# Top-32 attention: the mask product, the sign of the maximum and the place of the marks

**Profiler page.** One profiled execution on the slowest core, in us unless ns is written; L12 is line 12 of the kernel. 1 busy time (PEld: TensorE's weight loads), 2 busy tenths in 40 slices (PEclk: granted clock), 3 DMA queues, 4 the chain that ended last, 5 costly groups with the idle time before them and its releaser, 6 DMA issues. The chain is left out here.

```text
span 7695.9 us, 184897 instructions
## 1 busy us (share of the span) xinstructions
PE 6409.5 (83%) x72996; PEld 4332.5 (56%) x72996; DVE 5431.6 (71%) x12958; ACT 3653.4 (47%) x7743; POOL 1914.4 (25%) x3776
## 2 busy tenths in 40 slices
PE   1886799999999999996666458899996989999692
PEld 0453466666666666664445334577774667777471
DVE  6777577777777777777995448777777768777742
ACT  1333355555555555554443232366664456666320
POOL 0221233333333333331331310000000652000146
PEclk9888799999999999997676779899997999999796
DMA  1000000000000000000001000000001320000232
GB/s 41 2 2 2 18 2 2 2 2 3 2 2 2 2 2 3 2 2 4 1 1 46 4 1 4 12 1 1 1 1 45 78 68 18 1 1 1 65 95 83
DMA packets 92962, 121.33 MB, mean 16 GB/s; under 512 B 16308, under 2 KB 61752, under 8 KB 91800
## 3 DMA queue, kind: packets, MB, share of 16 engines
q1 hardware_dynamic: 74872, 74.60, 3.1%
q0 software_dynamic: 17280, 35.42, 2.0%
HBM read 71.31 MB, written 38.80 MB: 14 GB/s over the span
## 5 line engine op out<-in xcount | busy, mean ns | idle before, releaser
L823 DVE TENSOR_REDUCE ga_max<-ps 128x8 f32<-128x1024 f32 (+1 forms) x1152 | 1348.2, 1212 | 270.7 <-PE ps L621 254.2
L766 ACT ACTIVATE nx_all<-ps 128x1024 f32<-128x1024 f32 (+1 forms) x1152 | 1123.7, 1021 | 609.6 <-PE ps L654 603.3
L842 DVE TENSOR_TENSOR ga_turned<-ps,cols 128x512 bf16<-128x512 bf16 x576 | 398.3, 692 | 554.9 <-PE ps L628 554.9
L621 PE MATMUL ps<-ga_k,nx_all 32*128 32x128 f32 (+1 forms) x18432 | 692.3, 287 | 23.1 <-issue 22.1
L643 PE MATMUL ps<-nx_all,ga_k 32*128 32x512 f32 (+1 forms) x4608 | 666.0, 648 | 3.0 <-DVE ga_max L823 3.0
L548 POOL TENSOR_TENSOR nx_all<-ga_q,cols 128x512 f32<-128x512 f32 x576 | 587.3, 1041 | 297.2 <-ACT ga_q L773 297.2
L621 PEld LDWEIGHTS ps<-ga_k,nx_all 32*128 32x128 f32 x18432 | 585.2, 190 | 114.8 <-issue 68.3
L675 PE MATMUL ps<-nx_all,ga_v 128*18 128x128 f32 (+1 forms) x18432 | 635.2, 280 | 5.2 <-ACT nx_all L766 5.2
L760 ACT COPY ga_raw<-ps 128x256 f32<-128x256 f32 x576 | 214.7, 373 | 890.4 <-PE ps L683 886.5
L1189 DVE TENSOR_REDUCE wa_sums<-wa_p 128x4 f32<-128x480 f32 x512 | 332.4, 649 | 354.9 <-ACT wa_p L1131 354.9
L1131 ACT ACTIVATE wa_p<-ps,wa_max 128x120 f32<-128x120 f32 x2048 | 547.4, 395 | 2.8 <-DVE wa_max L1181 2.7
(11 more groups left out here) (470 smaller groups left out, 13261.4 us busy)
## 6 DMA issues: line engine op xcount, KB each, us to landing
answered_in_order<-nx_all SPq DMA_DIRECT2D x39, 256.0 KB, 2.0
cv_h<-conv_rows SPq DMA_DIRECT2D x8, 1024.0 KB, 5.6
kept_rows<-nx_all SPq DMA_DIRECT2D x2, 4096.0 KB, 17.4
answered<-nx_all SPq DMA_DIRECT2D x32, 256.0 KB, 2.0
answered_early<-nx_all SPq DMA_DIRECT2D x28, 256.0 KB, 2.5
wa_w<-in_a_w SPq DMA_DIRECT2D x2, 2048.0 KB
nxT_all<-in_m_w SPq DMA_DIRECT2D x2, 2048.0 KB, 19.2
out<-x_all SPq DMA_DIRECT2D x8, 512.0 KB, 3.2
```

The costliest lines, as they stand in the source:

```text
L621: mm = pe.matmul(k.ps[:, SS + rg, j * nk:(j + 1) * nk], qm[rows, e % 2, j, t * P:(t + 1) * P], k_sb[rows, e % 2, t * nk:(t + 1) * nk], sta ...
L766: act.activation(pT[0:nk, s % 2, 8 * half:8 * half + 8, :].rearrange("p h n -> p (h n)"), k.ps[0:nk, at:at + 2, :].rearrange("p a n -> p ( ...
L823: dve.tensor_reduce(negmax[:, s % 2, 8 * half:8 * half + 8].rearrange("p (a h) -> p a h", a=2), k.ps[:, SS + 2 * half:SS + 2 * half + 2, 0 ...
L842: dve.tensor_tensor(turned[:, s % 2, :, :], bc(k.ps[:, SO, 256:320].bitcast(BF).unsqueeze(1), [P, 4, P]), bc(k.cols[:, 8:12].unsqueeze(2), ...
```

**Old kernel.**

| quantity | value |
|---|---|
| median of 3 runs | 7686.88 us (7679.88 to 7689.89) |
| profiled execution | 7697.77 us, span 7695.9 us |
| mean granted TensorE clock | 0.91 |
| busy over the span: PE, DVE, ACT, POOL | 83%, 71%, 47%, 25% |
| 3870 to 3940 us (70 us of this layer): PE, DVE, ACT, POOL | 43.29, 69.28, 31.49, 23.20 us |
| granted TensorE clock in that stretch | 0.71 |

**Reference program.**

```python
scores = jnp.where(vision_mask[:, None, None, :], scores, -jnp.inf)
topv, topi = jax.lax.top_k(scores, K_TOP)          # K_TOP = 32
...
c_t = c_t * text_mask[..., None]
...
scale_in, shift_in = jnp.split(c_t @ W_film_in + b_film_in, 2, axis=-1)
```

**Modification.** The text mask's product with the inverted sums moves from VectorE to GpSimd (in the last round it stays on VectorE), the negation of the maximum moves from VectorE to ScalarE, and ScalarE makes the marks of a round ahead of that round's sums instead of ahead of the next round's exponentials.

```diff
--- before.py
+++ after.py
@@ -2525,14 +2525,16 @@
         q_ps, k_ps, v_ps = (k.sig(f"{n}_made", 1, G) for n in "qkv")
         q_in, k_in, v_in = (k.sig(f"{n}_in_sbuf", 1, G) for n in "qkv")
         s_ps = k.sig("scores_made", 1, G)
-        CH = 6
+        CH = 5
         chain = k.sig("dve_step", CH, G)
         marked = k.sig("max_found", H, G)
         found = k.sig("tops_found", 1, G)
         searched = k.sig("all_marked", 1, G)
         ex = k.sig("exp_done", 1, G)
         summed = k.sig("probs_summed", 1, G)
-        inverted = k.sig("sums_inverted", 2, G)
+        inverted = k.sig("sums_inverted", 1, G)
+        factors = k.sig("scores_masked", 1, G)
+        negated = k.sig("max_clipped", 1, G)
         ones_in = k.sig("marks_in_sbuf", 1, G - 1)
         kept = k.sig("probs_kept", 1, G)
         scaled = k.sig("probs_scaled", 1, G)
@@ -2575,8 +2577,12 @@
                         pool.tensor_tensor(carry[:, 3 * g:3 * g + 1], k.cols[:, 0:1], k.cols[:, 0:1], ALU.mult)
                         pool.tensor_tensor(wk[:, b], wk[:, b], sm[:, :, :], ALU.mult).then_inc(kept.sem, 1)
                         pool.wait_ge(kept.sem, kept.upto(1, g))
-                        pool.wait_ge(inverted.sem, inverted.upto(2, g))
+                        pool.wait_ge(inverted.sem, inverted.upto(1, g))
                         pool.tensor_tensor(carry[:, 3 * g:3 * g + 1], k.cols[:, 0:1], k.cols[:, 0:1], ALU.mult)
+                        r2 = rec[:, b].rearrange("p (h t) -> p h t", h=H)
+                        pool.tensor_tensor(r2, r2, bc(tm[:, g * TG:(g + 1) * TG].unsqueeze(1), [P, H, TG]),
+                                           ALU.mult).then_inc(factors.sem, 1)
+                        pool.wait_ge(factors.sem, factors.upto(1, g))
                         pool.tensor_tensor(wk[:, b], wk[:, b], bc(rec[:, b].unsqueeze(2), [P, W, NK]),
                                            ALU.mult).then_inc(scaled.sem, 1)
                     pool.wait_ge(f_in.sem, f_in.upto(1, g))
@@ -2700,6 +2706,9 @@
                     b = g % 2
                     if g:
                         act.wait_ge(kept.sem, kept.upto(1, g - 1))
+                    act.wait_ge(chain.sem, chain.upto(1, g))
+                    act.mul(negmax[:, b, :], tops[:, b, :, 0], -1.0).then_inc(negated.sem, 1)
+                    act.wait_ge(negated.sem, negated.upto(1, g))
                     for h in range(H):
                         act.wait_ge(marked.sem, marked.upto(h + 1, g))
                         for t in range(TG):
@@ -2744,8 +2753,6 @@
                 act.activation(dummy[:, :], k.cols[:, 1:2], ACT.Exp).then_inc(table.sem, 1)
                 act.wait_ge(table.sem, table.upto(1))
                 for g in range(G):
-                    if g:
-                        marks(g - 1)
                     exps(g)
                     if g >= 2:
                         take_reversed(g - 2)
@@ -2755,6 +2762,8 @@
                         take_turned(g - 1)
                         take_v(g)
                         take_film(g - 1)
+                    if g < G - 1:
+                        marks(g)
                     sum_up(g)
                 take_reversed(G - 2)
                 take_turned(G - 1)
@@ -2790,10 +2799,6 @@
                     b = g % 2
                     dve.wait_ge(summed.sem, summed.upto(1, g))
                     dve.reciprocal(rec[:, b], sums[:, b]).then_inc(inverted.sem, 1)
-                    dve.wait_ge(inverted.sem, inverted.upto(1, g))
-                    r2 = rec[:, b].rearrange("p (h t) -> p h t", h=H)
-                    dve.tensor_tensor(r2, r2, bc(tm[:, g * TG:(g + 1) * TG].unsqueeze(1), [P, H, TG]),
-                                      ALU.mult).then_inc(inverted.sem, 1)
 
                 for g in range(G):
                     b = g % 2
@@ -2811,7 +2816,6 @@
                         else:
                             link(last, g)
                         if n == 0:
-                            link(dve.tensor_scalar(negmax[:, b, :], tops[:, b, :, 0], -1.0, None, ALU.mult), g)
                             if g >= 2:
                                 dve.wait_ge(t_ps.sem, t_ps.upto(1, g - 2))
                         dve.memset(pad[:, 8 * b + 2 * n + 1:8 * b + 2 * n + 2], 0.0)
@@ -2835,8 +2839,12 @@
                         dve.scalar_tensor_tensor(wk[:, b], wk[:, b], TAKEN, sm[:, :, :], ALU.is_equal,
                                                  ALU.mult).then_inc(kept.sem, 1)
                         invert(g)
+                        dve.wait_ge(inverted.sem, inverted.upto(1, g))
+                        r2 = rec[:, b].rearrange("p (h t) -> p h t", h=H)
+                        dve.tensor_tensor(r2, r2, bc(tm[:, g * TG:(g + 1) * TG].unsqueeze(1), [P, H, TG]),
+                                          ALU.mult).then_inc(factors.sem, 1)
                         dve.wait_ge(kept.sem, kept.upto(1, g))
-                        dve.wait_ge(inverted.sem, inverted.upto(2, g))
+                        dve.wait_ge(factors.sem, factors.upto(1, g))
                         dve.tensor_tensor(wk[:, b], wk[:, b], bc(rec[:, b].unsqueeze(2), [P, W, NK]),
                                           ALU.mult).then_inc(scaled.sem, 1)
                     link.end_round()
```

**Predicted.** The prediction took a chain of ScalarE, GpSimd and TensorE, without VectorE, to bound the 34.13 us round; 3.3 us saved in each of fourteen rounds, 46 us, gave 7641 us, range 7618 to 7656.

**Effect.** Run time went down by 0.63%.

The changed kernel took 7647.02 us (median of 6 runs, 7631.01 to 7654.89) against 7694.16 us for the kernel before in runs on the same chips: ratio 0.9937, 95% interval 0.9921 to 0.9953, or about 48 us less. The profiled execution has a span of 7642.1 us.

The account below looks back on a forecast made before the run.

Parts of the forecast that it names:

- account of VectorE: VectorE, steady rounds: busy nearly all the time but not the limit; loses 67.7 us, 4.2 a round, and will wait.
- The ring that sets the round: Steady round of 34.13 us: closed by film copies, ScalarE's sums and marks, GpSimd's product, exponentials and TensorE's matmuls, without VectorE.
- The size of the gain: Steady rounds: exponentials start near 3869.3 instead of 3872.62, 3.3 us a round; fourteen rounds give 46 us.
- The price of VectorE's two instructions: Mask's product and negation on VectorE: moving them takes 44.0 and 23.7 us off it, 67.7 in all, 4.2 a round.
- the stall: VectorE held up in GpSimd's product: read as slack; if VectorE were the limit, gain near 67 us, time 7620.
- The forecast that VectorE stays ahead and waits for the sums: VectorE in the changed kernel: its 4.2 us a round exceeds 3.3, so it waits for sums instead of stalling.
- the prediction's sum: VectorE's loss over the kernel: 44.0 and 23.7 us, 67.7 in all or 4.2 a round.
- The way to slower: Marks wait for VectorE's search, VectorE for the sums: 1.91 us exposed a round, 15 rounds add 29 us, 7716; slower 0.03.

**Why the prediction was right, and where its account of VectorE missed.**

**Main cause.** The gain is the marks moved ahead of the sums together with the negation taken off VectorE; each needs the other. GpSimd's product of marks and exponentials then runs beside ScalarE's sums instead of behind them, ScalarE's wait for it falls from 4.48 to 0.72 us a round, and VectorE's search is early enough for the marks because the negation no longer stands in that product for 3.3 us. With both, and the mask's product left on VectorE, the kernel took 0.9924 of the time before; the full change took 0.9937, and the intervals overlap. The marks alone gave 0.9991, the two instructions taken off VectorE without the marks 0.9986, the marks with the mask's product alone taken off VectorE 0.9973. The mask's product on GpSimd added nothing that these runs show.

| marks ahead of the sums | negation | mask's product | round, us | ratio |
|---|---|---|---|---|
| no | VectorE | VectorE | 34.13 | 1 |
| no | ScalarE | GpSimd | 34.50 (three of 14: 31.65 to 32.54) | 0.9986 |
| yes | VectorE | VectorE | 32.83 | 0.9991 |
| yes | VectorE | GpSimd | 32.60 | 0.9973 |
| yes | ScalarE | VectorE | 30.72 | 0.9924 |
| yes | ScalarE | GpSimd | 30.72 | 0.9937 |

**The ring that sets the round: right.** A ring is a chain of work and waits that comes back to its start one round later; the longest sets the round. The prediction held that the round of the kernel before is closed by ScalarE, GpSimd and TensorE and that VectorE, busy 69.28 of 70 us, was not the limit. Taking both instructions off VectorE without moving the marks left the round at 34.50 us and turned the freed time into a wait of 4.5 us a round on average. Three of its rounds were shorter, 31.65 to 32.54 us; in them the film matmuls took 2.0 us at a granted clock of 1.00, against 3.64 us at 0.53 in a round of 34.50 us, so TensorE is in that ring. In its section Optimizing Scalar/DVE Operations, the page Perfetto Trace Analysis of the Trainium skill says that moving work to ScalarE or GpSimd may pay when VectorE is saturated. Here VectorE looked saturated by its busy share, and the round of 34.50 us shows that it was not the limit.

**The size of the gain: right.** Predicted were 3.3 us a round over 14 rounds, 46 us and 7641 us. The round fell by 3.41 us (34.13 to 30.72), 14 of which are 47.7 us; the measured ratio is worth 48 us and the time was 7647.02 us. The exponentials were to start 7.8 us after the film copies and started 7.6 us after them, where before it was 11.1 us; the rest of the round kept its length (23.02 us before, 23.10 after). The product came behind GpSimd's film work as forecast. The negation with its wait was estimated at 0.35 us; from the product's end to the exponentials it took 0.29 us (3870.38 to 3870.67).

**The price of VectorE's two instructions: wrong.** The prediction took what they cost in the old order, 67.7 us or 4.2 us a round, two thirds of it the mask's product, as what VectorE loses, and called the stall slack. The 4.2 us are a mean over all 16 rounds; in a steady round before they were 1.28 and 3.54 us, 4.8 in all. Near the start the same kernel shows the prices the other way round, 4.02 us for the negation and 0.17 for the mask's product:

```profile
3629.13 4.02 DVE L2814 TENSOR_SCALAR sa_negmax<-sa_tops 128x16 f32<-128x16 f32 x1
...
3637.72 0.17 DVE L2795 TENSOR_TENSOR sa_rec<-sa_rec,sa_tm 128x16 f32<-128x16 f32 x1
...
3863.23 1.28 DVE L2814 TENSOR_SCALAR sa_negmax<-sa_tops 128x16 f32<-128x16 f32 x1
...
3869.08 3.54 DVE L2795 TENSOR_TENSOR sa_rec<-sa_rec,sa_tm 128x16 f32<-128x16 f32 x1
```

Neither price is a property of the instruction. Each costs 0.17 us where GpSimd is idle and otherwise lasts until GpSimd's instruction ends. With the marks moved and the negation left on VectorE, GpSimd's product starts about 2.1 us after the search ends and the negation about 3.1 us after it, so the negation cost 3.32 us a round; the mask's product cost 0.17 us there, and 0.34 with the negation gone. The four search passes with the reciprocal take 29.2 us (30.72 less the wait of 1.49). Adding 3.33 and some 0.3 us for the mask's product and its waits gives 32.8, the round with the marks alone. So the stall, slack in the old order, became the limit in the new one wherever the negation stayed on VectorE; there all rounds kept their length whatever the granted clock (32.81 to 32.84 us at 0.66 to 0.76 with the marks alone). The forecast that VectorE stays ahead and waits for the sums held (1.5 us a round) because of the negation, not because of the 4.2 us. By the prediction's sum the mask's product was the larger part; with the marks moved, taking it alone off VectorE left the round at 32.60 us, and taking the negation alone off gave 30.72. That the forecast held in this step was luck: the change moved both.

**The way to slower: did not come.** The prediction feared that the marks, 1.91 us, would stand exposed between search and sums and add to every round. In the changed kernel the sums end 1.5 us after VectorE asks for them, and the round is still shorter by 3.41 us, since VectorE's own work of 29.2 us leaves room for that wait.

**What to carry to other kernels.**

An engine at 99% busy need not be the limit when its busy time holds instructions that are held up: follow the round through the waits of the other engines, then compare each ring's own work (30.7 us against 29.2 here) to see how much may be gained before the next one closes. When a reordering moves a long GpSimd instruction, check which short VectorE instructions it will now lie over; one that was cheap may become the dear one. Where the granted clock varies from round to round, see whether the round follows it: one that does has TensorE in its ring. A change of several parts can have a gain that none of the parts shows alone, so take single parts out of the full change too.

**What the runs showed of the hardware.**

Two VectorE instructions of 128x16 took 0.17 us or as long as the rest of a GpSimd instruction. The negation (one SBUF input and a constant) began 0.93 us into the 4.24 us product and took 3.33 us; the mask's product (two SBUF inputs) began 0.72 us into it in the kernel before and took 3.54 us; both ended within 0.03 us of the product's end. The reciprocal of the same size in the same stretch kept its 0.25 us, and `max` on 120 elements its 0.27 to 0.28 us. The Trainium skill, in SBUF — State Buffer, Who interferes with whom, says that GpSimd shares a pair of SBUF ports with VectorE, taken whole by whichever instruction comes first, that a VectorE instruction with two SBUF inputs, or one in a two-port mode, which a `tensor_scalar` can enter, contends for it, and that one with at most one SBUF input outside those modes does not. The four kinds of instruction here agree with that, if the negation ran in the two-port mode, which no row shows.

TensorE's eight film matmuls of 128x256 took 1.99 us at a granted clock of 1.00 (2.4 GHz) and 3.64 us at 0.53, near the level of 1.2 GHz, in two rounds of the same kernel, the one with both instructions off VectorE and the marks in the old place.
